# Row maxima of attention scores: two PSUM banks in one VectorE operation

### What is the reference?

```python
q = (xq @ wq.T + bq).reshape(Bq, Tq, H, hd).transpose(0, 2, 1, 3)
k = (xkv @ wk.T + bk).reshape(Bq, Tk, H, hd).transpose(0, 2, 1, 3)
...
scores = jnp.einsum('bhqd,bhkd->bhqk', q, k) / jnp.sqrt(jnp.asarray(hd, xq.dtype))
scores = scores + bias[None]
attn = jax.nn.softmax(scores, axis=-1)
out = jnp.einsum('bhqk,bhkd->bhqd', attn, v)
```

### Which lines change?

A tile's first two blocks now always lie in banks 0 and 1, and one VectorE operation takes the maximum over both. The third block lies in bank 2 or 3 in turns from tile to tile and has an operation of its own. The first and second block wait until the pair of the tile before is read, the third until the third block of the tile before the last is read. The maxima are stored in two columns for each tile in place of three, the semaphore counts 24 steps a head in place of 36, and the places of VectorE's decoder steps are restated in the new count.

```diff
-DECODER_VECTOR = (0,) * 8 + (20, 31, 32)
+DECODER_VECTOR = (14, 21, 22)
...
-        tops = [sb(f"tops{i}", [KT, NT, NC], fp32) for i in range(2)]
+        tops = [sb(f"tops{i}", [KT, NT, 2], fp32) for i in range(2)]
...
-                if u * NA + n >= A_BANKS:
-                    pe.wait_ge(maxed, u * NA + n + 1 - A_BANKS)
-                nc.tensor.matmul(a_ps[0:rows, n % A_BANKS, 0:w], m.queries[j][0:NPROD, KT * t:KT * t + rows],
+                k = u * NT + t
+                if c < PAIR and k:
+                    pe.wait_ge(maxed, 2 * k - 1)
+                elif c == PAIR and k > 1:
+                    pe.wait_ge(maxed, 2 * k - 2)
+                nc.tensor.matmul(a_ps[0:rows, c + (c == PAIR and k % 2), 0:w], m.queries[j][0:NPROD, KT * t:KT * t + rows],
                                  m.keys[j][0:NPROD, CH * c:CH * c + w], start=True, stop=True).then_inc(scored, 1)
...
-                for n in range(NA):
-                    for _ in range(DECODER_VECTOR.count(n) if u == 0 and n else 0):
+                for n in range(NM):
+                    for _ in range(DECODER_VECTOR.count(n) if u == 0 else 0):
                         next(decoder_steps)
-                    t, c = n // NC, n % NC
-                    rows, w = rows_of(t), CW[c]
+                    t, tile = n // 2, u * NT + n // 2
+                    rows = rows_of(t)
                     if n == 0:
                         dve.wait_ge(m.strip_in[i], 16 * (u // 2) + 16)
-                    x0 = CH * c - KT * t + STRIP0
-                    dve.wait_ge(scored, u * NA + n + 1)
-                    block_ps = a_ps[0:rows, n % A_BANKS, 0:w]
-                    nc.vector.tensor_tensor_reduce(
-                        out=block_ps, in0=block_ps, in1=m.strip[i][0:rows, x0:x0 + w], scale=1.0, scalar=-3e38,
-                        op0=ALU.add, op1=ALU.max, accum_out=tops[i][0:rows, t, c:c + 1]).then_inc(maxed, 1)
+                    dve.wait_ge(scored, u * NA + NC * t + (PAIR if n % 2 == 0 else NC))
+                    if n % 2 == 0:
+                        x0 = STRIP0 - KT * t
+                        block_ps = a_ps[0:rows, 0:PAIR, 0:CH]
+                        nc.vector.tensor_tensor_reduce(
+                            out=block_ps, in0=block_ps, in1=m.strip[i][0:rows, x0:x0 + PAIR * CH].rearrange("p (c x) -> p c x", c=PAIR), scale=1.0, scalar=-3e38,
+                            op0=ALU.add, op1=ALU.max, accum_out=tops[i][0:rows, t, 0:1]).then_inc(maxed, 1)
+                    else:
+                        x0 = PAIR * CH + STRIP0 - KT * t
+                        block_ps = a_ps[0:rows, PAIR + tile % 2, 0:CW[PAIR]]
+                        nc.vector.tensor_tensor_reduce(
+                            out=block_ps, in0=block_ps, in1=m.strip[i][0:rows, x0:x0 + CW[PAIR]], scale=1.0, scalar=-3e38,
+                            op0=ALU.add, op1=ALU.max, accum_out=tops[i][0:rows, t, 1:2]).then_inc(maxed, 1)
```

More of the change, by code:

```diff
@@ L54 @@
 A_BANKS = 4
+PAIR = 2
+NM = 2 * NT
 B_BANKS = NC
@@ L287, in _ @@
             place_shift(0)
-            sp.wait_ge(maxed, NA)
+            sp.wait_ge(maxed, NM)
             load_strip(sp, m, 2)
@@ L302, in _ @@
                 if u + 3 < H:
-                    sp.wait_ge(maxed, NA * (u + 2))
+                    sp.wait_ge(maxed, NM * (u + 2))
                     load_strip(sp, m, u + 3)
@@ L717, in _ @@
             decoder_steps = decoder()
-            for _ in range(DECODER_VECTOR.count(0)):
+            for _ in range(8):
                 next(decoder_steps)
@@ L721, in _ @@
                 i, j = u % 2, u % SLOTS
-                for n in range(NA):
-                    for _ in range(DECODER_VECTOR.count(n) if u == 0 and n else 0):
+                for n in range(NM):
+                    for _ in range(DECODER_VECTOR.count(n) if u == 0 else 0):
                         next(decoder_steps)
-                    t, c = n // NC, n % NC
-                    rows, w = rows_of(t), CW[c]
+                    t, tile = n // 2, u * NT + n // 2
+                    rows = rows_of(t)
                     if n == 0:
                         dve.wait_ge(m.strip_in[i], 16 * (u // 2) + 16)
-                    x0 = CH * c - KT * t + STRIP0
-                    dve.wait_ge(scored, u * NA + n + 1)
-                    block_ps = a_ps[0:rows, n % A_BANKS, 0:w]
-                    nc.vector.tensor_tensor_reduce(
-                        out=block_ps, in0=block_ps, in1=m.strip[i][0:rows, x0:x0 + w], scale=1.0, scalar=-3e38,
-                        op0=ALU.add, op1=ALU.max, accum_out=tops[i][0:rows, t, c:c + 1]).then_inc(maxed, 1)
+                    dve.wait_ge(scored, u * NA + NC * t + (PAIR if n % 2 == 0 else NC))
[11 more added lines that the diff above has]
+                            op0=ALU.add, op1=ALU.max, accum_out=tops[i][0:rows, t, 1:2]).then_inc(maxed, 1)
                 s = u * 6
-                dve.wait_ge(maxed, u * NA + NA)
+                dve.wait_ge(maxed, u * NM + NM)
                 nc.vector.tensor_reduce(shift[:, :], tops[i][:, :, :], AX.X, ALU.max, negate=True).then_inc(shift_step, 1)
```

### Where does the old version spend its time?

The page is one execution under the profiler, slowest core; times in us unless marked ns, Lnnn a source line. Parts: engine busy times, 40 slices in busy tenths (PEclk is TensorE's granted clock), DMA queues, the critical chain, the costliest instruction groups (busy, mean ns, idle before and its releaser), DMA issues. The chain is left out here.

```text
span 707.6 us, 12953 instructions; the slowest of 8 cores (696.5 to 707.6 us)
## 1 busy us (share of the span) xinstructions
PE 615.8 (87%) x4841; PEld 299.4 (42%) x4841; DVE 496.8 (70%) x1529; ACT 401.9 (57%) x595; POOL 26.6 (4%) x53
## 2 busy tenths in 40 slices
PE   4527959999999999999999999999986669699576
PEld 2324613444444444444444444444322334388446
DVE  4647664988989989989989989889800322489431
ACT  5631383666666666666666666666675074378521
POOL 3300000000000000000000000000000005000000
PEclk9755755999999999999999999999999589989867
DMA  5865541235324134133143143130000411221000
GB/s 145 178 97 160 169 88 30 49 93 123 76 60 114 39 81 108 42 86 87 45 104 90 28 116 78 41 81 2 5 5 2 107 34 20 83 78 68 1 0 4
DMA packets 28983, 49.87 MB, mean 70 GB/s; under 512 B 13013, under 2 KB 21785, under 8 KB 26857
## 3 DMA queue, kind: packets, MB, share of 16 engines
q1 hardware_dynamic: 28921, 49.04, 28.6%
HBM read 42.13 MB, written 6.07 MB: 68 GB/s over the span
## 5 line engine op out<-in xcount | busy, mean ns | idle before, releaser
L732 DVE CUSTOM_DVE_ANT_0 p_bank<-p_bank,strip 121x484 f32<-121x484 f32 (+2 forms) x576 | 362.8, 691 | 69.0 <-PE p_bank L394 69.0
L589 ACT ACTIVATE work<-p_bank 121x968 f32<-121x968 f32 x192 | 187.7, 978 | 158.7 <-PE p_bank L423 139.9
L394 PE MATMUL p_bank<-keys,queries 72*121 72x484 bf16 (+2 forms) x576 | 174.7, 405 | 17.6 <-DMA keys<-d_kp 11.9
L414 PE MATMUL p_bank<-queries,keys 111*121 111x484 bf16 (+2 forms) x576 | 156.7, 380 | 13.7 <-ACT work L589 7.5
L440 PE MATMUL p_bank<-work,values 121*32 121x361 f32 (+1 forms) x1536 | 155.1, 474 | 0.6 <-ACT work L591 0.6
L394 PEld LDWEIGHTS p_bank<-keys,queries 72*121 72x121 bf16 (+1 forms) x576 | 67.2, 140 | 150.5 <-DVE tops L732 102.4
L414 PEld LDWEIGHTS p_bank<-queries,keys 111*121 111x121 bf16 (+1 forms) x576 | 69.3, 135 | 94.8 <-ACT work L589 40.9
L591 ACT ACTIVATE work<-p_bank 121x476 f32<-121x476 f32 x192 | 107.8, 561 | 0.0
L732 DVE DVE_READ_ACCUMULATOR2_ANT tops<- 121x1 f32 (+1 forms) x576 | 82.2, 143 | 0.0
L423 PE MATMUL p_bank<-band,turn_in 108*32 108x284 bf16 (+13 forms) x1088 | 59.4, 256 | 0.0
L440 PEld LDWEIGHTS p_bank<-work,values 121*32 121x32 f32 (+1 forms) x1536 | 43.4, 111 | 1.3 <-ACT work L589 1.2
(11 more groups left out here) (248 smaller groups left out, 434.9 us busy)
## 6 DMA issues: line engine op xcount, KB each, us to landing
strip<-in_line SPq DMA_DIRECT2D x16, 1311.6 KB
queries<-d_qp SPq DMA_DIRECT2D x16, 203.1 KB
keys<-d_kp SPq DMA_DIRECT2D x16, 203.1 KB
t_krows<-d_kc SPq DMA_DIRECT2D x14, 203.1 KB
t_cbias<-in_cross_line SPq DMA_DIRECT2D x4, 564.1 KB
d_step<-step_rows SPq DMA_DIRECT2D x12, 135.4 KB
keys<-d_step SPq DMA_DIRECT2D x16, 101.5 KB
w<-in_w SPq DMA_DIRECT2D x1, 1536.0 KB, 10.4
```

What stands on the lines that cost most here:

```text
L394: nc.tensor.matmul(a_ps[0:rows, n % A_BANKS, 0:w], m.queries[j][0:NPROD, KT * t:KT * t + rows], m.keys[j][0:NPROD, CH * c:CH * c + w], sta ...
L414: far = nc.tensor.matmul(b_ps[0:rows, c, 0:CW[c]], m.keys[j][0:ROWS, KT * t:KT * t + rows], m.queries[j][0:ROWS, CH * c:CH * c + CW[c]], s ...
L589: nc.scalar.activation(out[:, 0:CH * LOW].rearrange("p (c x) -> p c x", c=LOW), b_ps[0:rows, 0:LOW, 0:CH], ACT.Exp).then_inc(low_exp, 1)
L732: nc.vector.tensor_tensor_reduce(out=block_ps, in0=block_ps, in1=m.strip[i][0:rows, x0:x0 + w], scale=1.0, scalar=-3e38, op0=ALU.add, op1= ...
```

### What were the times without the change?

| | before |
|---|---|
| median of 3 runs | 713.47 us (703.67 to 714.22) |
| the profiled execution's own time | 709.39 us |
| span of its slowest core (core 2; the others 696.5 to 703.6) | 707.6 us |
| TensorE matmuls (PE) busy | 615.8 us, 87% |
| VectorE (DVE) busy | 496.8 us, 70% |
| ScalarE (ACT) busy | 401.9 us, 57% |
| 60 to 72 us: PE and DVE busy, granted TensorE clock | 12.00 and 11.00 us, 0.50 |
| 140 to 300 us: PE and DVE busy, granted TensorE clock | 158.8 and 144.0 us, 1.00 |

### What was predicted before the run?

TensorE was taken to set the pace where the change acts. 713.5 us plus 6 us for 14 passages between heads and 2 us before the heads gave 721 us, range 709 to 729 us; within 2% had chance 0.82.

### Did it help?

The edit cost 2.3% of the run time.

| | before | with the change |
|---|---|---|
| median time, first comparison | 713.85 us (703.67 to 714.98, 4 runs) | 721.84 us (718.33 to 726.36, 4 runs) |
| ratio, first comparison | | 1.0228 [1.0162, 1.0294] |
| ratio, repeated later | | 1.0136 [1.0084, 1.0187] |
| VectorE busy | 496.8 us, 70% | 478.4 us, 66% |
| TensorE busy | 615.8 us, 87% | 623.4 us, 86% |

The kernel became slower. In the first comparison the medians lie 8.0 us or 1.1% apart; the ratio beside them is taken from fast executions alone, and which ones of the kernel before went into it is not on record. Busy times are those of the slowest core of the profiled execution: core 2 before and core 1 after, and core 1 spent part of the heads at a granted clock of 0.81.

A forecast was written before the change was run, and what follows sets the result against it.

The forecast's parts named there:

- VectorE's saving: In the sixteen heads, two operations a tile take some 1.8 us where three took 1.9; 0.1 us saved, counted as nothing.
- Passages between heads: From head to head, the first block waits for the whole pair: 0.44 us more for each of 14, 6 us.
- Before the heads: First twelve tiles, half clock: about five take 2.4 us against 1.85, 3 us; self-attention may hide some, so 2 us.
- the five tiles behind the first shift: Ahead of the heads, tiles prepared after the first twelve: they fall into TensorE's wait for the shift and cost nothing.
- The sum: Whole kernel: 713.5 us before, plus 6 us from head to head and 2 us ahead of the heads, 721 us.
- The number that the sum was put on: Whole kernel: time before the change, taken as 713.5 us; single runs differing by 10 us only widened the range.
- The strongest other way: Over 192 tiles VectorE's end, not TensorE's queue, releases the blocks: up to 19 us saved, half gives 704 us.

### Why was the prediction right about the path and too low in size?

The forecast was 721 us, 1.1% slower, within 2%. The median was 721.84 us, but the ratio in the same comparison was 1.0228 [1.0162, 1.0294], twice the forecast, and 1.0136 [1.0084, 1.0187] when it was repeated. In what follows an undisturbed core is one whose mean granted TensorE clock over its execution was 0.895 or more, and its time is the median of all such cores in all executions of a kernel.

**The main cause.** The change lets the first two score blocks of a tile start only when VectorE has finished both of the tile before, where four banks in turns had let them go ahead. With this order alone, and three maxima a tile as before, a head took 27.68 us against 27.28 before and 27.65 with the whole change, the kernel was 1.0183 [1.0077, 1.0289] times as long, and its median undisturbed core took 708.5 us against 700.2 before and 709.8 with the change. In the heads the operation over two banks adds nothing. In the stage before them it does: from the first maximum of head 0 to the first shift (the start of the first chain of seven shift operations) 28.9 us passed before, 31.8 with the order alone and 34.2 with the change. So 2.9 of these 5.3 us come from the order, and most of the other 2.4 from the merged operation, which has to wait until both blocks are written.

**VectorE's saving is worth nothing.** Right. Its busy time fell by 18.4 us, 0.10 us a tile as forecast, and its idle time in front of the maxima rose from 69.0 to 99.5 us. TensorE sets the pace in the heads: the tiles between two passages take 2.24 us before and after.

**Passages between heads: forecast 0.44 us each and 6 us in all.** Right in mechanism and nearly in size. Between two heads VectorE does seven shift operations, and TensorE, which may no longer run ahead, waits behind them. The forecast put 3.14 us between TensorE's first passes over a head's first and second tile, and 3.07 us were measured. A head grew by 0.37 us, 5.2 us over 14. When the seven shift operations were divided so that the pair no longer stood behind them, a head took 26.83 us, and the kernel with the rest of the change in it was at 1.0073 [1.0037, 1.0109].

**Before the heads: forecast 2 us. This is the step that failed.** The prediction had reckoned 2.4 us a tile at half clock in place of 1.85, and 2.39 us was measured. It then counted only five such tiles, 3 us, and took a third off, on the guess that the decoder's self-attention would hide it. Nothing was hidden, and the self-attention made it worse. Its matmuls stand in TensorE's queue between the two blocks of a pair, and there 3.05 us pass from pair to pair in place of 2.39: of the first six tiles on core 2 four took 2.39 us and two 3.05. In the kernel before, VectorE read on through the same matmuls without a gap. The stretch from the first maximum to the first shift grew by 5.3 us (28.9 to 34.2, each the mean of eight cores in two executions). With the 17 tiles ahead of the heads left as before, and the rest changed, it was back at 29.1 us and the median undisturbed core at 705.0 us, 4.8 us less than with the whole change. That the five tiles behind the first shift cost nothing fits this, since 4.8 us is not more than 5.3.

**The sum.** 5.2 and 5.3 us make 10.5 us, and the undisturbed cores show 9.6 us (700.2 to 709.8), against 8 us forecast. The same reckoning gives 8.5 us for the order alone (14 times 0.40 and 2.9), and 8.3 were measured. Up to here the prediction was short by 1.6 us on the cores and by 2.5 us in its terms: its passages were 0.8 us too dear and its early tiles 3.3 us too cheap.

**The number that the sum was put on.** The base was one number, 713.5 us, as if every execution were the same. The prediction had looked at the 10 us between single runs and only widened the range for it. The kernel before has two levels: executions in which every core's mean clock is 0.896 or more (703.6 to 709.2 us), and others in which one or more cores are below that (711 to 723 us, and one at 762). The first comparison set executions of the changed kernel of which 3 in 4 had such cores (722.1 us in the mean of the four) against a base near 706 us (722.1 divided by 1.0228), the faster level of the kernel before. Its four listed times there are 703.67, 713.47, 714.22 and 714.98 us, and between the medians, 713.85 and 721.84 us, lie 8.0 us or 1.1%. On the chip where both kernels always had such cores, the cost was 1.36%, 9.7 us of 714.3. That the remaining 0.9% of the first ratio is this clock is argued from the spans and clocks of the cores (720 us at 0.88 beside 706 us at 0.91 in one execution) and not shown for the kernel before, whose clocks in the first comparison are known for one execution only.

**Luck.** That 721 us was met to within 1 us is in part luck: the cost on like cores was 9.6 us and not 8, and base and result each mix the two levels in their own way.

**The strongest other way.** That VectorE's end, and not TensorE's queue, releases the blocks and 704 us follow. It fell: in the heads VectorE waits for TensorE in about nine tiles of twelve before, 0.3 us each, and in ten of twelve after, 0.4 us each. It was not at every tile, as the prediction had read, but the tiles without a wait are those behind the chain of shift operations.

### What carries over to other kernels?

Merging operations on the reading side also merges the releases of their buffers. Before it is done, ask how far the writer could run ahead while the reader was late, and look at the places where the reader is late (here a chain of seven small operations, 1.5 us, between heads), not at the steady stretch, where a tile took 2.24 us with the change and without.

A merged reader also starts later, when all its buffers are written. Where reader and writer take turns, that counts: at half clock a tile took 1.85 us with four banks in turns, 2.10 with the stricter order and 2.39 with the merged operation, and other work in the writer's queue between the merged buffers made it 3.05.

Where an engine with time to spare has a chain that delays the release of a buffer, divide the chain; but follow what the chain's result has to reach, since a shift that was ready 2.6 us later made some heads wait for its transfer.

Before a forecast within 2%, look whether the executions of the kernel before lie at one level or two, and forecast a ratio at a level.

### What did the runs show of the hardware?

A granted clock of 0.81, between the levels 0.50 and 1.00, came to neighbouring pairs of cores (0 and 1, 4 and 5) beside cores of the same die at 1.00, and ended near 189 us at all of them. Two heads took some 31.7 us there in place of 27.65. Cores with such a mean clock (below 0.895) took about 10 us more than the others, 710.4 against 700.2 us in the kernel before; they appeared in 9 of 23 executions of the same unchanged kernel on one chip and in 14 of 14 on another. No profile of the unchanged kernel caught one, so that theirs is the same stretch at 0.81 is inferred.

A wait of 2.3 us for a transfer, in the middle of dense work, was followed by some 10 us at the lower clock level (0.50), so that the head took 34.05 us in place of 26.83: the wait cost three times its own length. In the kernel whose seven shift operations were put off behind the next head's first two tiles, a wait of 1.77 us was followed by 10 us at 0.50.

Two banks read by one VectorE operation across the gap between them (968 elements, 1172 ns) cost 210 ns less than two operations of 691 ns. The second 484 elements took 481 ns, 0.99 ns each, as much as the difference between 691 ns for 484 elements and 1282 ns for the 1083 of another operation of this kernel gives. Operations in a row overlap at their ends (maxima of 0.69 us start 0.62 us apart), so VectorE gained only 0.10 us a tile.
